# Grouped queries and output projection in bf16 passes, rows normalised and stored by halves of the tiles

## The diff under test

In the grouped queries the sum of squares takes a high and a low bf16 pass, with the low half made by GpSimd, and both halves of a head share one root. The root is spread by four transposes of a broadcast column in place of the product of ones with a diagonal matrix that VectorE built. The bf16 copy of the scaled query moves from VectorE to ScalarE. TensorE's order goes by heads: projections of head h, squares of head h-1, spread of head h-2.

In the output stage the f32 matmuls become three bf16 passes, whose low halves GpSimd and VectorE make, and the tiles of the first half go back to rows, are normalised and transposed between the passes of the second. In the expert stages the last pair's down projections are reordered so that the first half ends earlier. All residual norms but those of the first two layers work by halves of four tiles. The last expert stage stores each half of the rows itself, in place of a store stage behind a barrier.

```diff
-def residual_norm(env, v, c, n, y_of):
-
-    for t in range(NT):
-        v.wait_ge(n.y_ready, t + 1)
-        v.tensor_tensor(env.z[:, t, :], env.x_rows[:, t, :], y_of(t), ALU.add).then_inc(n.y_used, 1)
-    v.wait_ge(n.y_used, NT)
-    norm_stats(env, v, c, env.z, n)
-    norm_apply(env, v, env.z, env.x_rows, n)
+def residual_norm(env, v, c, n, add):
+
+    for h in range(2):
+        for t in half_of(h):
+            v.wait_ge(n.y_ready, t + 1)
+            add(t).then_inc(n.y_used, 1)
+        v.wait_ge(n.y_used, (h + 1) * NT // 2)
+        norm_stats(env, v, c, env.z, n, h)
+    for h in range(2):
+        norm_apply(env, v, env.z, env.x_rows, n, h)
...
-def store_result(env):
-
-    nc = env.nc
-    with ExitStack() as ctx:
-        stored = env.sem("stored")
-        block = ctx.enter_context(nc.Block())
-
-        @block.sync
-        def _(sp):
-            for h in range(2):
-                sp.dma_start(env.out.rearrange("(t h) s d -> h s t d", h=2)[h],
-                             env.x_rows[h * SP:h * SP + S, :, :]).then_inc(stored, 16)
-            sp.wait_ge(stored, 32)
...
+            if last:
+                rows_out = env.out.rearrange("(t h) s d -> h s t d", h=2)
+                for q in range(2):
+                    sp.wait_ge(norm.x_ready, (q + 1) * NT // 2)
+                    for h in range(2):
+                        sp.dma_start(rows_out[h][:, q * NT // 2:(q + 1) * NT // 2, :],
+                                     env.x_rows[h * SP:h * SP + S, q * NT // 2:(q + 1) * NT // 2, :]).then_inc(stored, 16)
+                sp.wait_ge(stored, 64)
...
+            for u in (0, 2, 4, 1, 3):
+                down(UNITS - NU + u)
+            back_to_rows(0)
+            down(UNITS - 1)
+            back_to_rows(1)
...
-                act.wait_ge(down_ps, UNITS - 1 + h)
+                act.wait_ge(down_ps, UNITS - 3 * (1 - h))
...
+            pool.memset(one16[:, :], 1.0).then_inc(one_ready, 1)
+            for h in range(GH + 1):
+                if h < GH:
+                    for i in (2 * h, 2 * h + 1):
+                        pool.wait_ge(q_copied, i + 1)
+                        if i >= 4:
+                            pool.wait_ge(ss_ps, i // 2 - 1)
+                        pool.tensor_tensor(sql[:, i % 4, :], sq[:, i % 4, :], upper(sq[:, i % 4, :]),
+                                           ALU.subtract).then_inc(sq_low, 1)
+                if h:
+                    pool.wait_ge(var_ready, h)
+                    if h >= 3:
+                        pool.wait_ge(rb_ps, 2 * (h - 2))
+                    pool.tensor_tensor(rs[:, (h - 1) % 2, :], var[:, (h - 1) % 2, :], env.minus_half[0:QT, 0:8],
+                                       ALU.pow).then_inc(rs_ready, 1)
...
+            def squares(h):
+                if h:
+                    pe.wait_ge(var_ready, h)
+                pe.wait_ge(sq_low, 2 * h + 2)
+                for f in range(2):
+                    i = 2 * h + f
+                    for t in range(4):
+                        at = slice(t * QT, (t + 1) * QT)
+                        for part in range(2):
+                            m = pe.matmul(ps[0:QT, 4, 4 * f + t:4 * f + t + 1],
+                                          sql[:, i % 4, at] if part else upper(sq[:, i % 4, at]), one16[:, :],
+                                          start=(part == 0), stop=(part == 1))
+                m.then_inc(ss_ps, 1)
+
+            def spread(h):
+                pe.wait_ge(rs_ready, h + 1)
+                for f in range(2):
+                    i = 2 * h + f
+                    if i >= 3:
+                        pe.wait_ge(qn_ready, i - 2)
+                    for t in range(4):
+                        m = pe.transpose(ps[:, 5 + i % 3, t * QT:(t + 1) * QT],
+                                         rs[:, h % 2, 4 * f + t:4 * f + t + 1].broadcast_to([QT, P]),
+                                         env.ident[0:QT, 0:QT])
+                    m.then_inc(rb_ps, 1)
...
-                    for t in range(4):
-                        m = pe.matmul(ps[0:QT, 3 + i % 2, t:t + 1], sq[:, i % 2, t * QT:(t + 1) * QT],
-                                      env.ones[:, 0:1], start=True, stop=True)
-                    m.then_inc(ss_ps, 1)
-                if j - 2 >= 0:
-                    i = j - 2
-                    pe.wait_ge(dg_ready, i + 1)
-                    if i >= 2:
-                        pe.wait_ge(q_done, i - 1)
-                    pe.matmul(ps[:, 5 + i % 2, 0:N], env.ones[0:QT, :],
-                              dg[:, i % 2, :, :].rearrange("p t q -> p (t q)"), start=True, stop=True).then_inc(rb_ps, 1)
+            pe.wait_ge(one_ready, 1)
+            for h in range(GH + 2):
+                if h < GH:
+                    project(2 * h)
+                    project(2 * h + 1)
+                if 1 <= h <= GH:
+                    squares(h - 1)
+                if h >= 2:
+                    spread(h - 2)
...
+            def high(i):
+                act.wait_ge(qn_ready, i + 1)
+                act.activation(normed(i, 0), source(i), ACT.Copy).then_inc(hi_done, 1)
+
+            for h in range(GH + 2):
+                if h < GH:
+                    copies(2 * h)
+                    copies(2 * h + 1)
+                if h >= 2:
+                    high(2 * h - 4)
+                    high(2 * h - 3)
...
-                    c.link(v.tensor_copy(hi, src))
-                    v.tensor_tensor(lo, src, hi, ALU.subtract).then_inc(q_done, 1)
-                if j < U:
-                    v.wait_ge(rs_ready, j + 1)
-                    v.tensor_tensor(dg[:, j % 2, :, :], bcast(env.ident[0:QT, 0:QT], 1, 4),
-                                    bcast(rs[:, j % 2, :], 2, QT), ALU.mult).then_inc(dg_ready, 1)
+
+            def variance(h):
+                v.wait_ge(ss_ps, h + 1)
+                if h >= 2:
+                    v.wait_ge(rs_ready, h - 1)
+                v.tensor_scalar(var[:, h % 2, :], ps[0:QT, 4, 0:8], 1.0 / GD, 1e-6, ALU.mult, ALU.add).then_inc(var_ready, 1)
+
+            def scaled(i):
+                v.wait_ge(rb_ps, i + 1)
+                if i >= 4:
+                    v.wait_ge(hi_done, i - 3)
+                    v.wait_ge(q_done, i - 3)
+                v.scalar_tensor_tensor(qn[:, i % 4, :], q32[:, i % 6, :], coef[:, 0:1], ps[:, 5 + i % 3, 0:N],
+                                       ALU.mult, ALU.mult).then_inc(qn_ready, 1)
+
+            def low(i):
+                v.wait_ge(hi_done, i + 1)
+                v.tensor_tensor(normed(i, 1), source(i), normed(i, 0), ALU.subtract).then_inc(q_done, 1)
...
+        def low_of(eng, b, sem):
+            src = heads[:, b:b + 2, :].rearrange("p b n -> p (b n)").bitcast(F32)
+            return eng.tensor_tensor(hl[:, b:b + 2, :].rearrange("p b n -> p (b n)"), src, upper(src),
+                                     ALU.subtract).then_inc(sem, 1)
...
+            def project(f, c, part, first=False, last=False):
+
+                for h in range(GH):
+                    if f == 0 and c == 0 and part == 1 and h % 4 == 0:
+                        pe.wait_ge(wl_ready, h // 4 + 1)
+                    at = slice(c * P, (c + 1) * P)
+                    moving = hl[:, f * HB:(f + 1) * HB, h * S:(h + 1) * S] if part == 2 else \
+                        high[:, f * HB:(f + 1) * HB, h * S:(h + 1) * S]
+                    m = pe.matmul(ps[:, 2 * f + c, 0:HB * S], wl[:, h, at] if part == 1 else upper(w[:, h, at]), moving,
+                                  start=(first and h == 0), stop=(last and h == GH - 1))
+                return m
...
-                    for h in range(GH):
-                        m = pe.matmul(ps[:, 2 * f + c, 0:HB * S], w[:, h, c * P:(c + 1) * P],
-                                      heads[:, f * HB:(f + 1) * HB, h * S:(h + 1) * S], start=(h == 0), stop=(h == GH - 1))
-                    m.then_inc(y_ps, 1)
...
+            for c in range(KD):
+                project(0, c, 0, first=True)
+                project(0, c, 1)
+            pe.wait_ge(hl_pool, 3)
+            pe.wait_ge(hl_dve, 1)
+            for c in range(KD):
+                project(0, c, 2, last=True).then_inc(y_ps, 1)
+            project(1, 0, 0, first=True)
+            back_to_rows(0)
+            project(1, 0, 1)
+            project(1, 1, 0, first=True)
+            project(1, 1, 1)
+            pe.wait_ge(hl_pool, 7)
+            project(1, 0, 2, last=True).then_inc(y_ps, 1)
+            transpose_pe(env, pe, post, env.x_rows, (0, 1), half_of(0))
+            project(1, 1, 2, last=True).then_inc(y_ps, 1)
+            back_to_rows(1)
+            transpose_pe(env, pe, post, env.x_rows, (0, 1), half_of(1))
...
-            residual_norm(env, v, c, post, lambda t: ps[:, 4 + t % 4, 0:D])
+            v.wait_ge(loaded, 64)
+            for n in range(4):
+                part = slice(4 * n, 4 * n + 4)
+                src = w[:, part, :].rearrange("p h e -> p (h e)")
```

(210 more changed lines are left out.)

## The program it belongs to

```python
# x: (16, 56, 256), f32; 16 query heads of 128 channels
q = rmsnorm((x @ Wq + bq).reshape(16, 56, 16, 128), qn_w, eps=1e-6)     # mean of squares over the 128 channels
...                                                                   # attention of q over 1500 context rows
y = attended.reshape(16, 56, 2048) @ Wo
x = layernorm(x + y, eps=1e-5)                                          # over the 256 channels of each row
y = sum_over_chosen_experts(weight * ((silu(x @ Wgate) * (x @ Wup)) @ Wdown))
x = layernorm(x + y, eps=1e-5)
```

## The kernel as it stood

| | before |
|---|---|
| median of three runs (lowest, highest) | 2396.52 us (2391.23, 2397.3) |
| profiled execution, its own time | 2396.31 us |
| profiled execution, its span | 2394.2 us |
| TensorE matmul busy | 2179.4 us, 91% |
| VectorE / GpSimd / ScalarE busy | 1592.2 / 1512.4 / 1177.7 us |
| TensorE busy, 920 to 980 us (grouped queries) | 60.00 of 60 us |

### One profiled run, no edit

One profiled execution on the slowest core, in us unless ns is written; L12 is line 12 of the kernel. 1 busy time (PEld: TensorE's weight loads), 2 busy tenths in 40 slices (PEclk: granted clock), 3 DMA queues, 4 the chain that ended last, 5 costly groups with the idle time before them and its releaser, 6 DMA issues. The chain is left out here.

```text
span 2394.2 us, 58436 instructions
## 1 busy us (share of the span) xinstructions
PE 2179.4 (91%) x24476; PEld 1702.3 (71%) x24476; DVE 1592.2 (67%) x3160; ACT 1177.7 (49%) x2097; POOL 1512.4 (63%) x1334
## 2 busy tenths in 40 slices
PE   5888888999788779699999999999999999977997
PEld 4666667878644556488888888888888888844553
DVE  4799988777646777466666676767676767613334
ACT  4767777767411334255555555555555555501111
POOL 5334434323154423399999999999999999911663
PEclk8999999999889779899999999999999999988999
DMA  6455454545150000200000000000000000011531
GB/s 173 130 150 142 144 168 123 156 128 152 53 167 23 35 1 1 75 28 2 28 27 28 28 28 28 28 3 26 28 28 27 28 28 2 2 36 41 166 123 27
DMA packets 91198, 156.16 MB, mean 65 GB/s; under 512 B 14661, under 2 KB 70690, under 8 KB 90682
## 3 DMA queue, kind: packets, MB, share of 16 engines
q1 hardware_dynamic: 84794, 140.14, 19.1%
q0 software_dynamic: 6144, 12.30, 2.1%
HBM read 89.94 MB, written 25.58 MB: 48 GB/s over the span
## 5 line engine op out<-in xcount | busy, mean ns | idle before, releaser
L2163 DVE SCALAR_TENSOR_TENSOR gc_s<-ps,gc_rk,gc_mask 128x224 f32<-128x224 f32 x768 | 305.0, 446 | 228.8 <-PE ps L1981 225.2
L408 POOL TENSOR_TENSOR ll_cl<-ll_c,ll_ch 128x1000 bf16<-128x1000 f32 x48 | 107.8, 2247 | 352.0 <-ACT ll_ch L660 352.0
L1902 POOL TENSOR_TENSOR gc_pl<-gc_s 128x896 bf16<-128x896 f32 x192 | 319.7, 1679 | 7.9 <-ACT gc_s L2109 7.9
L2098 ACT ACTIVATE x_chan<-ps,cols 128x512 f32<-128x512 f32 (+1 forms) x192 | 130.0, 677 | 348.6 <-PE ps L1947 348.5
L1998 PE MATMUL ps<-gc_vf,gc_s 128*112 128x129 bf16 x1536 | 286.1, 225 | 0.0
L1998 PE MATMUL ps<-gc_vf,gc_pl 128*112 128x129 bf16 x1536 | 284.0, 222 | 0.0
L1998 PE MATMUL ps<-gc_vl,gc_s 128*112 128x128 bf16 x1536 | 283.3, 219 | 0.0
L1959 PE MATMUL ps<-gc_wh,gc_chl 128*128 128x128 bf16 x3072 | 279.6, 220 | 0.2 <-ACT gc_kf L2099 0.2
L1959 PE MATMUL ps<-gc_wl,gc_chl 128*128 128x128 bf16 x1536 | 265.3, 220 | 0.0
L2109 ACT ACTIVATE gc_s<-gc_s 128x896 f32<-128x896 f32 x192 | 183.0, 953 | 146.8 <-DVE gc_s L2197 143.8
L780 DVE SCALAR_TENSOR_TENSOR ll_fl<-ps,ll_fh 125x512 bf16<-125x512 f32 x384 | 246.5, 683 | 4.5 <-ACT ll_fh L664 4.1
(11 more groups left out here) (264 smaller groups left out, 6036.9 us busy)
## 6 DMA issues: line engine op xcount, KB each, us to landing
ll_c<-in_ctx_t SPq DMA_DIRECT2D x48, 500.0 KB, 6.5
ll_kk<-ll_kh SPq DMA_DIRECT2D x384, 62.5 KB, 2.4
gc_chl<-ctx_split SPq DMA_DIRECT2D x32, 750.0 KB, 5.9
ll_kk<-ll_kl POOLq DMA_DIRECT2D x192, 62.5 KB, 2.2
ctx_split<-ll_ch SPq DMA_DIRECT2D x48, 250.0 KB, 6.0
ctx_split<-ll_cl SPq DMA_DIRECT2D x48, 250.0 KB, 6.3
e_wtb<-e_rows SPq DMA_DIRECT2D x24, 448.0 KB, 5.1
e_w<-in_w1b SPq DMA_DIRECT2D x8, 736.0 KB, 4.4
```

Of the source, the lines that this page charges most:

```text
L1902: pool.tensor_tensor(pl[:, h, lo:hi, :], s[:, h, lo:hi, :], high_of(h, lo, hi, 0, QN), ALU.subtract).then_inc(p_ready, 1)
L2163: m = v.scalar_tensor_tensor(s[:, k % 2, t, :].rearrange("p (a q) -> p a q", q=S), ps[:, SC_BANK[j % 2], o:o + QN].rearrange("p (a q) -> p ...
```

## Timing with the edit

The changed kernel takes 2361.07 us (median of four runs, 2357.24 to 2361.99) against 2396.69 us of before on the same chip, 35.6 us less in the medians. The profiled execution has a span of 2360.1 us, 34.1 less than before.

| stage | before, us | after, us | difference |
|---|---|---|---|
| linear layers (code unchanged) | 663.1 | 660.7 | -2.4 |
| first expert stage | 113.8 | 112.3 | -1.5 |
| ternary stage up to its output matmuls (code unchanged) | 102.6 | 109.2 | +6.6 |
| ternary stage, rest | 15.5 | 13.8 | -1.7 |
| grouped queries | 100.9 | 78.4 | -22.5 |

A forecast was written before the change was run, and what follows sets the result against it. The prediction took TensorE to bound both rewritten stages, grouped queries and output stage. Savings of 13 + 13 + 3 + 1.7 + 4, about 35 us, gave 2362 us, with a range of 2351 to 2376.

The forecast's parts named there:

- Queries: Grouped queries: bf16 squares and four transposes cut a unit from 2.72 to about 2.3 us; 32 units give back 13 us.
- Output stage: Output stage: 8 us less from the projection in three bf16 passes and 5 us less behind the last matmul.
- The tail behind the last pass: Output stage, from last matmul to last copy: 13.1 us shrinks to about 8, as only four tiles are left.
- The three bf16 passes in place of the f32 matmuls: Output projection of 50.3 us: 192 matmuls take 37.4 us, plus 2 for slow start and 3 for transposes; 8 us less.
- the transposes put between: Output projection: transposes placed between the bf16 passes were allowed 3 us.
- First expert stage: First expert stage: norms by halves hide the 1.64 us root and overlap the last down projections; 3 us less.
- Rest of the ternary stage: Ternary stage: the norm by halves hides the root of 1.64 us; 1.7 us less.
- Last expert stage and store: Kernel end: last rows stored without a barrier, after about 3 us less of norm; 4 us less.
- The feared case: Grouped queries: heads don't overlap, a pair takes 7.8 us, not 5.44; costs 38 us, kernel 2412; chance of slower 0.02.

## Looking back

### Why the prediction was right, and where its terms were off

The forecast of 2362 us was right: the kernel takes 2361.07, where the one before took 2396.69. The main cause of the outcome is the grouped queries, where TensorE works without a gap before and after but for the ends of the stage: a head cost it 5.44 us before and 3.94 now, and with this stage alone changed the stage fell from 100.9 to 78.3 us and the kernel by 19.0 us. Of the 1.5 us per head, the squares in bf16 give about 0.6 and the spread by transposes 0.9; with the squares alone put back to f32 the stage grew by 9.3 us.

The total came out right with terms that were not. That it hit within 1 us is luck: the queries gave 9.5 us more than forecast, the other terms 7.5 less, and unchanged code took 2.6 us more. The terms:

- **Queries, 13 us forecast, 22.5 measured.** The mechanism was right, both new terms were sized too high. The forecast gave eight squares 0.5 us, for which it had no row, and four transposes 0.15 each; rounded up to 2.3 us a unit (half a head) that gives 13 us, unrounded it would have given 14.4. They took 0.41 us and 0.10 each, 1.97 a unit. The 0.15 came from sixteen f32 transposes of the output stage before, shown as 2.39 us, a duration that runs to the end of the last one and takes in waits for the banks that eight adds of VectorE, 2.74 us, free; eight transposes of 112 columns that follow each other without a wait show 0.79 us from the first start to the next instruction.
- **Output stage, 13 us forecast, 7.9 measured.** The tail behind the last pass was sized rightly: 13.1 to 8.8 us. The three bf16 passes in place of the f32 matmuls were to save 8 us and saved 3.8, 50.3 to 46.5 us. The step that failed is that the low halves would be ready in time: VectorE and GpSimd made them at the same time, and VectorE's tiles grew from 1.21 to as much as 4.19 us. TensorE waited 0.20 and 3.15 us for them, and in the 3.2 us behind the longer wait its granted clock was 0.50 in place of 1.00, which cost some 1.6 us more. With GpSimd held back until VectorE was done, the passes took about 41.4 us and the whole stage 59.3, 13.4 less than before and close to the forecast (the transposes put between took 1.7 us where 3 were allowed); the kernel took 2354.7 us. The page "SBUF — State Buffer" of the Trainium skill, section "SBUF: two separate sides", says that a VectorE instruction with two SBUF inputs and a GpSimd instruction that reads SBUF need the same pair of ports, which one of them holds for its whole instruction. The trace agrees: a tile of 1.21 us behind a GpSimd instruction of 3.17 us (one low half with VectorE idle) could by an estimate take up to 4.38, and 4.19 was seen; GpSimd's memset, 1.81 us, which reads nothing, ran beside the second tile when GpSimd was held back, and the tile took 1.21 us.
- **First expert stage, 3 us forecast, 1.5 measured.** The rest seems to be given back, which no run isolates: TensorE waits 0.58 us for the fifth low half that the new order wants early, and takes the first half's transposes, about 0.9 us, ahead of the last down projection.
- **Rest of the ternary stage, 1.7 us forecast and 1.7 measured.** The root of 1.64 us is hidden.
- **Last expert stage and store, 4 us forecast, 3.1 measured** (4.5 with the ends by halves alone changed and 3.6 to 4.7 in two more profiles that keep them, so the term was about right).

These five add up to 36.7 us. The profiles differ by 34.1, because unchanged code took 2.6 us more in all. Most of that is the ternary stage up to its output matmuls, 102.6 us before and 109.2 after. TensorE over that whole part (columns: start and end; length, busy us and instructions, granted clock, DMA share, GB/s), before, after, and with the queries alone changed:

```profile
776.90:879.50 102.60, 85.46 (x794) 0.79 0.06 22
```

```profile
773.00:882.20 109.20, 92.93 (x795) 0.72 0.06 20
```

```profile
776.70:886.10 109.40, 86.73 (x794) 0.76 0.06 20
```

A share of full speed below 1 means that TensorE spent part of the stretch at 1.2 in place of 2.4 GHz. In the changed kernel the same matmuls took 7.5 us more at the lower clock. With only the queries changed, which come after that stage, the part is as long for another reason: TensorE was busy 1.3 us more than before, but its matmuls of queries and keys (L1443) once waited 6.32 us, against 1.5 at most before, since VectorE's scaling of a 128x256 tile took 3.50 us beside GpSimd's subtraction of 128x2048 f32, and 0.23 away from it. The lower clock goes with the ends by halves: the four kernels that have them took 106.2 to 109.2 us at 0.72 to 0.74, the one before and the one with only the output stage changed 102.6 and 102.5 at 0.79. Each figure is one profile of its kernel. That the earlier ends bring the lower clock fits all seven profiles but is not shown, and how they would stays open. If they do, they give back there some 4 to 7 us of what the change gains.

The feared case, that a longer chain of engines would not overlap the next head, so that a head takes 7.8 us (a price for which no row was given), didn't come: TensorE was busy 57.6 of 57.6 us from 902 to 959.6. There was little to spare: GpSimd has 3.6 us of work in a head's 3.94.

### What to carry to other kernels

Where TensorE never idles, price each small f32 instruction by the distance between starts and not by a group's busy time: here sums over partitions in two bf16 passes cost 0.82 us where f32 cost 1.50, and a column spread by transposes cost half of a product with a diagonal matrix. Before moving elementwise work to GpSimd, look at what VectorE does in the same microseconds, and order the two if TensorE waits for VectorE's part: two waits brought 5.5 us of the stage here. And set stages that weren't touched beside each other first, since a clock or a collision of two engines that differs there can hide or feign several microseconds; the stage's length alone doesn't tell which, its busy time and its longest wait do.

### What the runs showed of the hardware that was not expected

- Elementwise subtractions with two inputs in SBUF on VectorE and GpSimd at the same time slow each other: 1.21 to 4.19 us for a 128x1024 tile on VectorE, and 12.57 to 16.68 us for GpSimd's four.
- A bf16 matmul of one column with 112 weight columns starts every 0.05 us; an f32 one, shown as two instructions, every 0.19 (1.50 us for eight).
- VectorE's scaling of one 128x256 bf16 tile, a single SBUF tensor, took 0.23 us alone and 3.50 us beside GpSimd's subtraction of 128x2048 f32.
- A wait of TensorE of 3.15 us was followed by 3.2 us at a granted clock of 0.50, some 1.6 us more than at 1.00.
- The same unchanged part of a stage took 102.5 to 109.2 us in six profiles, at granted clocks of 0.79 to 0.72, and 109.4 in a seventh through a wait of 6.32 us.
